# Attention over a graph on one core: the fix-up chain of the live edges moves from behind the products into the last two tiles

### What is the reference?

```python
def _L0_gnn_ref(inst_feature, aggregator_matrix, rel_pair_index, Wq, bq, Wk, bk):
    sub, obj = rel_pair_index[:, 0], rel_pair_index[:, 1]              # E = 10000 pairs, all below 1500
    q = (inst_feature[sub] @ Wq.T + bq).reshape(-1, HEADS, DK)         # x is 2048 x 512, 8 heads of 64
    k = (inst_feature[obj] @ Wk.T + bk).reshape(-1, HEADS, DK)
    att = ((q * k).sum(-1) / np.sqrt(DK)).T
    scores = jnp.zeros((HEADS, n, n)).at[:, sub, obj].set(att)
    scores = jnp.where(mask[None], -jnp.inf, scores)                   # mask: no link in adj (2048 x 2048)
    scores = scores.at[:, di, di].set(1e-07)
    aggregator_factor = jax.nn.softmax(scores, axis=2).sum(axis=0) / HEADS
    return aggregator_factor @ inst_feature
x = _layernorm(x + _L0_gnn_ref(x, adj, ...), axis=-1)
```

### Which lines change?

The slot steps move from behind the last product into the products of tiles 14 and 15 (the table `steps`), and VectorE's and ScalarE's orders change to match. The query bias is added by VectorE, the key bias as a dot product for each head, and the two bias matmuls go. A slot's degree and diagonal mark come from a one-hot matmul (`pick`) instead of the gathered row. Rows of the last tile are no longer saved, gathered or scattered: two one-hot matmuls (`last_rows`) carry the slots' coefficients and corrections to tile 15's rows, which are stored once; gather and scatter skip indices at or above the last tile by a bounds check. Columns are turned along the free axis by a transpose instead of a matmul with the identity. In the first rounds x is loaded by ScalarE's queue, adj by SyncE's from a packed copy, the high products of a round come before its low products, and there are 7 warm-ups instead of 11. Cut to its core:

```diff
-    XS = 6
+    XS = 5
+    AHEAD = 4
...
-    WARM_UPS, WARM_COLS = 11, H // P
+    WARM_UPS, WARM_COLS = 7, H // P
...
-                sp.dma_start(a_round[:, r % 4, :, 0:n * P],
-                             adj_blocks[0:FIRST, :, k0 * P:(k0 + n) * P].rearrange("t p n -> p t n")).then_inc(a_first[r % 4], 16)
-
-            for r, (k0, n) in enumerate(zip(STARTS, ROUNDS)):
-                first_load(r, k0, n)
-                if r == 0:
+                sp.dma_start(a_round[:, r % 4, 0:n * FIRST * P],
+                             adj_first[:, k0 * FIRST * P:(k0 + n) * FIRST * P]).then_inc(a_block[r % 4], 16)
+                if r == 3:
...
+            def last_stores():
+                store(LAST - 1)
+                sp.wait_ge(fast.last_done, 1)
+                sp.dma_start(out[LAST * P:N, :], xs[:, LAST, :]).then_inc(fast.last_stored, 16)
+                sp.wait_ge(sem.out_done, 16 * LAST)
+                sp.wait_ge(fast.last_stored, 16)
...
+            def gather_before_last():
+                g.indirect_dma_start(prow, None, prod_rows[0:LAST * P, :], bass.IndirectOffsetOnAxis(ids_i[:, 0:1].bitcast(u32), 0),
+                                     bounds_check=LAST * P - 1, oob_is_err=False).then_inc(one.rows_in, 16)
+
+            def scatter_before_last():
+                g.indirect_dma_start(out, bass.IndirectOffsetOnAxis(ids_i[:, 0:1].bitcast(u32), 0), yfix, None,
+                                     bounds_check=LAST * P - 1, oob_is_err=False).then_inc(one.y_out, 16)
...
+            gather_before_last()
+
+            gp.wait_ge(sem.out_done, 16 * LAST)
+            gp.wait_ge(one.y_norm, 1)
+            scatter_before_last()
...
+            def load_x(r):
+                k0, n = STARTS[r], ROUNDS[r]
+                act.dma_start(xs[:, k0:k0 + n, :],
+                              x[k0 * P:(k0 + n) * P, :].rearrange("(k p) c -> p k c", p=P)).then_inc(x_r[r % XS], 16)
+
+            for r in range(AHEAD):
+                load_x(r)
...
+            def lead_slots():
+                dve.wait_ge(fast.lead_steps, 1)
+                v.tensor_reduce(leads[:, :], same_sub, AX.X, ALU.max).then_inc(fast.lead_steps, 1)
+                dve.wait_ge(fast.lead_steps, 2)
+                v.tensor_scalar(terms[:, 2:3], leads[:, :], -1.0, 1.0, ALU.mult, ALU.add).then_inc(fast.lead_steps, 1)
+                v.tensor_scalar(last_rows, slot_no[:, :], float(LAST * P - 1), subm[:, 0:1], ALU.add, ALU.is_equal).then_inc(fast.selectors, 1)
+                v.tensor_scalar(tile_no, slot_no[:, 0:T], -1.0, slot[:, 0:1], ALU.add, ALU.is_equal).then_inc(fast.mark_steps, 1)
+
+            def slot_marks():
+                dve.wait_ge(fast.mark_rows, 1)
+                dve.wait_ge(fast.mark_steps, 1)
+                v.tensor_tensor(chosen, main[:, 0, 0:2 * T].rearrange("p (t c) -> p c t", c=2),
+                                tile_no.unsqueeze(1).broadcast_to([P, 2, T]), ALU.mult).then_inc(fast.mark_steps, 1)
+                dve.wait_ge(fast.mark_steps, 2)
+                v.tensor_reduce(marks[:, :], chosen, AX.X, ALU.add).then_inc(fast.mark_steps, 1)
+
...
+            def slot_coefs():
                 dve.wait_ge(one.row_sums, 1)
-                dve.wait_ge(one.rows_in, 16)
-                row_shares(one, 0, e2)
+                dve.wait_ge(fast.mark_steps, 3)
+                row_shares(one, 0, e2, marks)
                 dve.wait_ge(one.coef, 1)
                 dve.wait_ge(one.x_obj, 16)
                 edge_rows(one, 0)
                 x_share(one, 0)
-                fixed_rows(one, 0, e0[:, :])
+
+            def last_terms():
+                dve.wait_ge(one.w_col, 1)
+                dve.wait_ge(one.d_col, 1)
+                dve.wait_ge(fast.lead_steps, 3)
+                v.tensor_scalar(terms[:, 0:2], wd[:, :], terms[:, 2:3], None, ALU.mult).then_inc(fast.terms, 1)
+
+            def slot_based():
+                dve.wait_ge(one.d_col, 1)
+                dve.wait_ge(one.x_sub, 16)
+                dve.wait_ge(one.corr, 1)
+                v.scalar_tensor_tensor(xsub[:, :], xsub[:, :], df, e0[:, :], ALU.mult, ALU.add).then_inc(one.xd, 1)
+
+            def last_based():
+                dve.wait_ge(fast.last_terms, 1)
+                v.tensor_scalar(last_share[:, :], main[:, 0, 2 * T + 2:2 * T + 3], -1.0, 1.0, ALU.mult, ALU.add).then_inc(fast.last_steps, 1)
+                dve.wait_ge(fast.last_steps, 1)
+                v.scalar_tensor_tensor(last_coef[:, 0:1], wrow[:, LAST:T], last_share[:, 0:1], main[:, 0, 2 * T:2 * T + 1], ALU.mult, ALU.add).then_inc(fast.last_steps, 1)
+                v.scalar_tensor_tensor(last_coef[:, 1:2], drow[:, LAST:T], last_share[:, 0:1], main[:, 0, 2 * T + 1:2 * T + 2], ALU.mult, ALU.add).then_inc(fast.last_steps, 1)
+                dve.wait_ge(fast.last_steps, 3)
+                dve.wait_ge(fast.last_corr, 1)
+                v.scalar_tensor_tensor(xs[:, LAST, :], xs[:, LAST, :], last_coef[:, 1:2], main[:, 1, :], ALU.mult, ALU.add).then_inc(fast.last_steps, 1)
+
+            def slot_stats():
+                dve.wait_ge(one.xd, 1)
+                dve.wait_ge(one.rows_in, 16)
+                v.scalar_tensor_tensor(yfix, prow[:, 0:H], wf, xsub[:, :], ALU.mult, ALU.add).then_inc(one.y, 1)
+                dve.wait_ge(one.y, 1)
+                v.bn_stats(fstats[:, :], yfix).then_inc(one.y_stats, 1)
+                dve.wait_ge(one.y_stats, 1)
+                v.bn_aggr(fmv[:, :], fstats[:, :]).then_inc(one.y_aggr, 1)
+
+            def slot_norm():
+                fixed_scale(one, 0)
+
+            def last_row():
+                dve.wait_ge(fast.last_steps, 4)
+                dve.wait_ge(sem.products, T)
+                v.scalar_tensor_tensor(xs[:, LAST, :], main[:, LAST % 4, :], last_coef[:, 0:1], xs[:, LAST, :], ALU.mult, ALU.add).then_inc(sem.y_sum, 1)
+
+            def last_norm():
+                dve.wait_ge(sem.shift, 2 * LAST + 2)
+                v.tensor_scalar(xs[:, LAST, :], xs[:, LAST, :], rs[:, LAST:T], sh[:, LAST:T], ALU.mult, ALU.add).then_inc(fast.last_done, 1)
...
+                        mm(main[:, t, :], m_first[:, k, t, :], xh[:, k, :], start=(k == 0), stop=False)
+                pe.wait_ge(sem.x_low, r + 1)
+                for t in range(FIRST):
+                    for k in range(k0, k0 + n):
+                        last = mm(main[:, t, :], m_first[:, k, t, :], xl[:, k, :], start=False, stop=(k == T - 1))
+                    if k0 + n == T:
+                        last.then_inc(sem.products, 1)
...
-                return mm(dst, column.broadcast_to([P, P]), ident[:, :], start=True, stop=True)
+                return nc.tensor.transpose(dst, column.broadcast_to([P, P]), ident[:, :])
...
+            def fast_marks():
+                pe.wait_ge(fast.selectors, 1)
+                pe.wait_ge(sem.counts_kept, len(COUNT_SETS))
+                pe.wait_ge(sem.y_sum, LAST - 2)
+                pe.wait_ge(sem.raw_copied, LAST - 2)
+                mm(main[:, 0, 0:2 * T], pick, mark[:, :, :].rearrange("p t c -> p (t c)"), start=True, stop=True).then_inc(fast.mark_rows, 1)
...
+            def fast_last_terms():
+                pe.wait_ge(fast.terms, 1)
+                pe.wait_ge(fast.selectors, 2)
+                mm(main[:, 0, 2 * T:2 * T + 3], last_rows, terms[:, :], start=True, stop=True).then_inc(fast.last_terms, 1)
+
+            def fast_last_corr():
+                pe.wait_ge(one.cx, 1)
+                pe.wait_ge(fast.selectors, 2)
+                pe.wait_ge(sem.y_sum, LAST - 1)
+                pe.wait_ge(sem.raw_copied, LAST - 1)
+                mm(main[:, 1, :], last_rows, cx, start=True, stop=True).then_inc(fast.last_corr, 1)
...
                 (13, 9): [
-                    lambda: compact(one, 0, LOTS[3]),
-                ],
-                (13, 14): [
                     lambda: prefix(4),
                 ],
-                (14, 3): [
+                (13, 13): [
                     lambda: compact(one, 0, LOTS[4]),
+                ],
+                (13, 15): [
                     lambda: counts(14),
                 ],
-                (14, 5): [
+                (14, 1): [
                     lambda: counts(15),
                 ],
+                (14, 7): [
+                    lambda: fast_ids(),
+                ],
+                (14, 11): [
+                    lambda: fast_turn(),
+                ],
+                (14, 12): [
+                    lambda: fast_query(),
+                    lambda: fast_keys(),
+                ],
+                (15, 0): [
+                    lambda: fast_rows(),
+                ],
+                (15, 5): [
+                    lambda: fast_marks(),
+                ],
+                (15, 6): [
+                    lambda: fast_sums(),
+                ],
                 (15, 10): [
-                    lambda: fast_ids(),
-                ],
-                (15, 16): [
-                    lambda: fast_turn(),
-                    lambda: fast_biases(),
```

(252 more changed lines are left out.)

423 lines of the change are left out of this document (169 added, 254 removed).

### What did one profiled run look like?

How to read it: one execution, slowest core, us unless ns; L and a number is a source line. 1 busy time by engine, 2 the same in 40 slices (tenths; PEclk the granted TensorE clock), 3 DMA queues, 4 the chain that set the end, 5 groups by cost and what they waited for, 6 DMA issues and landing times.

```text
span 165.3 us, 2366 instructions
## 1 busy us (share of the span) xinstructions
PE 147.4 (89%) x808; PEld 109.8 (66%) x808; DVE 102.8 (62%) x260; ACT 89.2 (54%) x122; POOL 91.8 (56%) x95
## 2 busy tenths in 40 slices
PE   5999799999998899999999999999999999963320
PEld 2477588887776687778788777778778885423200
DVE  2486499934749896399764470599597353037570
ACT  3333423110889888988999407889415806700500
POOL 6777878778878777777777777773003000200002
PEclk9999999999999999999999999999999999999555
DMA  4899999999999766239501993140314741500001
GB/s 133 259 325 334 345 351 362 394 407 401 395 395 356 267 236 219 70 127 287 157 3 33 288 392 119 36 145 18 127 64 118 283 174 59 189 14 0 0 6 63
DMA packets 18612, 32.85 MB, mean 199 GB/s; under 512 B 3874, under 2 KB 9634, under 8 KB 17060
## 3 DMA queue, kind: packets, MB, share of 16 engines
q1 hardware_dynamic: 13300, 27.35, 47.5%
q10 hardware_dynamic: 2448, 4.22, 7.1%
q0 software_dynamic: 2848, 1.10, 3.3%
HBM read 23.99 MB, written 8.67 MB: 198 GB/s over the span
## 4 chain that ended last, share of the span: by engine, by line
PE 59%; DVE 16%; DMA 14%; issue 4%; ACT 2%; SPq 2%; POOLq 1%; DVEq 0%
PE main L1070 24%; PE main L1071 23%; DMA xs<-x 8%; DMA a<-adj_blocks 6%; DVE xl L612 3%; DVE folds L619 2%; PE e L1135 2%; PE e L1144 2%; DVE m L615 2%; PE e L1149 2%; DVE folds L634 1%; DVE xs L660 1%; PE e L1163 1%; PE e L1115 1%; PE e L1092 1%
## 5 line engine op out<-in xcount | busy, mean ns | idle before, releaser
L1070 PE MATMUL main<-xh,m 128*128 128x512 f32 x256 | 102.7, 401 | 1.5 <-DVE m L615 1.4
L1071 PE MATMUL main<-xl,m 128*128 128x512 f32 x256 | 100.0, 391 | 0.0
L331 POOL DMA_INDIRECT adjv<-adj,idx x79 | 86.2, 1092 | 24.7 <-issue 23.8
L1070 PEld LDWEIGHTS main<-xh,m 128*128 128x128 f32 x256 | 48.0, 188 | 12.9 <-issue 3.5
L1071 PEld LDWEIGHTS main<-xl,m 128*128 128x128 f32 x256 | 48.1, 188 | 9.2
L426 ACT ACTIVATE a<-a,minus 128x2048 f32<-128x2048 f32 x9 | 18.0, 1999 | 7.3 <-DMA a<-adj_blocks 6.1
L393 ACT ACTIVATE xh<-xs 128x512 fp32r<-128x512 f32 (+1 forms) x11 | 9.1, 827 | 17.6 <-DMA xs<-x 17.6
L428 ACT ACTIVATE m<-a,ones_f 128x2048 fp32r<-128x2048 f32 x9 | 18.1, 2008 | 0.3
L400 ACT ACTIVATE stage<-main 128x512 f32<-128x512 f32 x16 | 9.4, 586 | 16.2 <-PE main L1071 8.2
L634 DVE TENSOR_TENSOR folds<-m 128x1024 bf16<-128x1024 f32 x12 | 14.5, 1216 | 2.7 <-ACT m L428 2.6
L660 DVE SCALAR_TENSOR_TENSOR xs<-main,wrow,xs 128x512 f32<-128x512 f32 x12 | 9.0, 748 | 9.9 <-ACT stage L400 7.4
(11 more groups left out here) (142 smaller groups left out, 114.5 us busy)
## 6 DMA issues: line engine op xcount, KB each, us to landing
a<-adj_blocks SPq DMA_DIRECT2D x12, 1024.0 KB, 9.6
prod_rows<-stage ACTq DMA_DIRECT2D x16, 257.0 KB, 3.8
out<-xs SPq DMA_DIRECT2D x16, 256.0 KB
xs<-x SPq DMA_DIRECT2D x5, 512.0 KB, 9.5
a<-adj_blocks SPq DMA_DIRECT2D x5, 512.0 KB, 10.2
xs<-x SPq DMA_DIRECT2D x6, 256.0 KB, 5.4
a<-adj_blocks SPq DMA_DIRECT2D x6, 256.0 KB, 5.7
adjv<-adj,idx POOLq DMA_INDIRECT x79, 5.7
```

Of the source, the lines that this page charges most:

```text
L331: g.indirect_dma_start(adjv[:, c:c + 1], None, flat, bass.IndirectOffsetOnAxis(idx[:, c:c + 1].bitcast(u32), 0)).then_inc(adj_lot[lot], 16)
L1070: mm(main[:, t % 4, :], mask, xh[:, k, :], start=(k == 0), stop=False)
L1071: last = mm(main[:, t % 4, :], mask, xl[:, k, :], start=False, stop=(k == T - 1))
```

### How long did it take before?

| | |
|---|---|
| median of three runs | 166.64 us (165.74 to 167.1) |
| profiled execution | 167.09 us, span of its trace 165.3 us |
| TensorE (matmuls) | 147.4 us busy, 89% of the span |
| products (lines 1070 and 1071) | 512 matmuls, from 6.24 us to 136.8 us, 0.23 us apart |
| TensorE waiting for the masks of the first rounds | 1.4 us, in two waits |
| first x block: load issued, TensorE's first product | 1.27 us, 6.24 us (11 warm-up matmuls end at 6.3 us) |
| VectorE takes up the last lot of gathered links (live<-adjv) | 116.65 us |
| after the last product | 136.8 us to 165.3 us |

### What happened to the run time?

Run time went down by 3.8%.

The changed kernel takes 160.55 us (median of four, 158.62 to 160.96) against 166.44 us before: a ratio of 0.962, with a 95% interval of 0.954 to 0.971. The profiled execution took 158.62 us, with a span of 156.5 us against 165.3 us.

What follows compares the result with a forecast made beforehand. TensorE was taken to bound the kernel up to 136.8 us, the serial slot chain behind it; last product near 150.3 us plus 8.8 us gave a span near 159 us, predicted time 160.0 us, between 156.0 and 164.0 us.

Steps and rivals of the forecast that it cites:

- The work on TensorE stays; it moves between the products, for about 11.5 us: Tiles 14 and 15: query, key, attention-row, correction, transpose and small matmuls add about 11.5 us among products; bias matmuls (1.9 us) go.
- 2.5 us of waits for slot steps in tiles 14 and 15: Among the products of tiles 14 and 15: an allowance of 2.5 us for TensorE waiting on slot steps.
- The start gives back 0.7 us and most of 1.4 us, and the wait for the last links eats it: First rounds: 0.7 us from fewer warm-ups and x's own queue, most of 1.4 us round waits; tile 13's wait eats it.
- 8.8 us from the last product to the end: Behind the last product: VectorE's leftover slot work 1.7 us, last row's sum to scale 3.3 us, one store 3.8 us.
- The sum: Whole kernel: last product ends near 136.8 + 11.5 + 2.5 - 0.5 = 150.3 us, span near 159 us, time 160.0 us.
- The way to slower, a stalled TensorE paying the whole chain again: Tiles 14 and 15: slot steps lack inputs, the 25 us chain is paid again, about 170 us; slower given 0.04.

### Why was the prediction right?

The main cause of the measured 5.9 us (166.44 to 160.55 us) is that the chain of the slots, which ran alone for 28.5 us behind the last product, runs beside the products of tiles 14 and 15, and that the last tile's rows no longer pass through memory behind them. The last product moves back by 13 us and the end follows it after 6.7 us. Both parts are needed: in a second set of runs, where the changed kernel took 158.3 us and the kernel before 166.4 us, the changed kernel with TensorE's slot steps alone put back behind the products took 168.2 us, and with the last tile alone put back through save, gather and scatter 165.5 us, so either undoing gives back the whole gain or nearly so.

- **The work on TensorE stays; it moves between the products, for about 11.5 us.** Right. From the fifth tile to the end of the last product TensorE is busy for 109.75 us, before 98.25 us: 11.5 us more. Query and keys take 3.55 and 3.43 us there, the correction 1.14 us, where it took 2.09 us behind the products. From 136.8 us to 148.2 us TensorE is busy for 10.82 of 11.40 us and the granted clock is 1.00; before, in the stretch of the attention rows and the correction, from 148.2 us to 161.9 us, it was busy for 4.74 of 13.70 us and the clock was 0.67.
- **2.5 us of waits for slot steps in tiles 14 and 15.** Too large. The trace shows 0.34 us before the sums and 0.24 us before the correction, 0.6 us in all; the other eight of the ten steps that the table puts into these tiles found their inputs ready.
- **The start gives back 0.7 us and most of 1.4 us, and the wait for the last links eats it.** Half right: the wait for the links grows where TensorE comes earlier, but the start gave back little or nothing. TensorE's first product comes at 6.04 us instead of 6.24 us, but it waits 1.8 us for x before the last of the first rounds, and runs slowly behind it: from 34 us to 40 us the granted clock is 0.72, a mix of its two levels (1.2 and 2.4 GHz). TensorE went on to the fifth tile 1.2 us later than before in one execution and 0.3 us earlier in another (at 38.86 and 37.34 us, 37.65 us before). Either way the end hardly moved: 156.5 and 156.0 us of span, since TensorE waited 0.7 us for the links in the first and 1.6 us in the second. One of the two reasons given for the earlier start, a queue of its own for x, was wrong: with x put back on SyncE's queue the first product came at 5.35 us, 0.7 us earlier, and the kernel took 157.99 us against 158.3 us, no measurable difference.
- **8.8 us from the last product to the end.** Too large by 2.1 us: it is 6.7 us. The store of the last rows was sized by the 3.8 us of the saves of raw products, but such stores land after 2.4 us (median of 16); VectorE is free 1.0 us behind the last product, not 1.7 us; sum, statistics, deviation and scale take 3.0 us, not 3.3 us.
- **The sum.** The last product was forecast at 150.3 us and comes at 149.8 us; this is in part luck. The waits in tiles 14 and 15 were 1.9 us smaller than allowed, and the start and the links, put at a gain of 0.5 us, cost 1.0 us in this trace. The span is 156.5 us, not 159 us, and the time lies 2.1 us over it, not 1.3 us. This execution is the shortest of its four (158.62 us); the others took 160.41 to 160.96 us, and what they lost isn't shown, as none of them has a trace. So it is luck in part, too, that the forecast of 160.0 us lies 0.6 us from the median of 160.55 us.
- **The way to slower, a stalled TensorE paying the whole chain again.** It didn't happen, by the 0.6 us of waits above. What TensorE does wait for is GpSimd: with the last 19 of 79 gathers left out, and with them their live pairs, the kernel took 156.67 us, 1.6 us under the changed kernel's 158.3 us (on two chips on which the kernel before took the same 166.4 us) and 3.0 us under the mean of its eight executions.

The chain of waits of the changed kernel puts 54% of the span on GpSimd's gathers, and it would be wrong to read this as 54% to be gained: without the last 19 gathers, which ended them over 23 us earlier, the time fell by only these 1.6 to 3.0 us. The chain names whoever came last at each join; TensorE, with products to run all the while, had waited for the links for just 0.7 us in one trace and 1.6 us in the other.

Behind the last product it is VectorE's order that holds the last row back:

```profile
149.24 0.75 DVE L938 SCALAR_TENSOR_TENSOR xs<-xs,last_coef,main 128x512 f32<-128x512 f32 x1
...
150.30 0.55 DVE L848 TENSOR_SCALAR late<-late,frs,fsh 128x512 f32<-128x512 f32 x1
150.76 0.74 DVE L955 SCALAR_TENSOR_TENSOR xs<-main,last_coef,xs 128x512 f32<-128x512 f32 x1
```

The last row's sum (150.76 us) waits for the slots' scale (150.30 us) ahead of it in VectorE's order, not for the last product (149.8 us). That another order gains this 1 us wasn't tried.

### What carries over to other kernels?

A serial chain behind a busy engine can be moved into that engine's last tiles, step by step where its inputs are ready; but here the gain came only when nothing that still needs the last tile kept a trip through memory behind it, so ask of every step of the chain whether it depends on the last product. A small one-hot matmul that carries corrections to the rows of the last tile (1.02 us of TensorE's time here) took those rows out of a save, a gather and a scatter; with these left in place the end came 14.5 us behind the last product, not 6.7 us. And a share in the chain of waits is not a price: find how far behind the next engine was, or take the work away and measure.

### What did the runs show of the hardware?

GpSimd's gathers are not all alike: most of their issues take 0.94 to 0.95 us, some up to 1.98 us. Over six traces with all 79 gathers, 13 to 20 of them take over 1.3 us; from the first to the end of the last they take 107.0 us in the trace with 13 long ones and 112.1 us in the one with 20. The timelines of GpSimd and VectorE, in the changed kernel's trace, show one such pair:

```profile
66.55 0.95 POOL L356 DMA_INDIRECT adjv<-adj,idx  x1 [0.30 <-issue]
67.81 1.92 POOL L356 DMA_INDIRECT adjv<-adj,idx  x1 [0.31 <-issue]
```

```profile
67.68 1.22 DVE L676 TENSOR_TENSOR folds<-m 128x1024 bf16<-128x1024 f32 x1 [0.24 <-PE e L1230]
```

The sum of VectorE had begun 0.13 us before the long gather; it ended at 68.90 us, and the gather 0.83 us later, as if it had begun only then. Over the six traces 99 of 474 gathers took over 1.3 us. Of the 91 that began while such a sum of two SBUF halves ran, 64 did, ending 0.81 to 1.96 us behind VectorE's instruction, 38 of them 0.81 or 0.82 us behind it; 25 of the other 27 began in the last 0.42 us of the sum. Of those that began while VectorE read from PSUM, none did (29 beside `xs<-main,wrow,xs`, 53 beside `folds<-e,distinct` of 128x1280), nor any of 20 beside the statistics of one SBUF tile. The Trainium skill, "SBUF — State Buffer", section "SBUF: two separate sides", says that VectorE and GpSimd share a pair of SBUF ports under an exclusive lock, which VectorE takes in its two-port fast modes or, against a GpSimd instruction that reads SBUF, with two SBUF inputs, and that GpSimd can't write DMA descriptors while a fast mode has the pair; these traces agree, by the 64 of 91 against none of 102. Two SBUF inputs aren't the whole rule: beside the mask instruction `m<-a` of 128x1024, which has one, 15 of 22 were long (whether it ran in a fast mode, no trace shows), and beside `xs<-stage,wrow,xs`, which has two, none of 8, though seven of these began in its last 0.42 us. How much the 13 to 20 long gathers of a trace cost in the end was not measured by itself.

The clock of the first rounds was the other surprise. In the changed kernel's trace, TensorE idled for 1.80 us ahead of the last round; the low products of this round, eight matmuls, then took 3.10 us instead of 1.97 us in the round before:

```profile
29.70 1.97 PE L1315 MATMUL main<-xl,m 128*128 128x512 f32 x8
33.48 2.64 PE L1311 MATMUL main<-xh,m 128*128 128x512 f32 x8 [1.80 <-ACT xh L429]
35.92 3.10 PE L1315 MATMUL main<-xl,m 128*128 128x512 f32 x8
```

In the second trace of the same kernel TensorE came to this round with a wait of 0.18 us, and began it at nearly the same time:

```profile
33.58 2.12 PE L1311 MATMUL main<-xh,m 128*128 128x512 f32 x8 [0.18 <-ACT xh L429]
35.53 1.98 PE L1315 MATMUL main<-xl,m 128*128 128x512 f32 x8
```

The stretch from 34 us to 40 us in the first trace and in the second; the granted clock is the third figure from the end, 0.72 and 1.00:

```profile
34.00:40.00 6.00, 6.00 (x34) 4.45 (x34) 3.15 (x4) 2.74 (x3) 4.85 (x4) 0.72 0.51 204
34.00:40.00 6.00, 6.00 (x48) 4.40 (x46) 3.25 (x4) 2.65 (x3) 4.65 (x5) 1.00 0.86 302
```

The first trace's round took 5.4 us up to the fifth tile, the second's 3.8 us: the lower clock behind the wait cost 1.6 us. The wait itself cost nothing against the second trace, whose rounds before this one ended 1.7 us later. The clock fell in two more traces in the same way, behind a wait of TensorE for links: of 1.67 us with the last tile put through memory (clock 0.50, the lower level, from 110.6 us to 113.8 us), and of 2.07 us without the last 6 gathers (0.50 from 111.7 us to 115.0 us).
